# Cutting two experts' weights ahead of the first expert tile and six beside later steps, with self-product norms

## The chip, the cores and the metric

The kernel runs on one core of one Trainium2 chip. The metric is the device time of one execution in microseconds (us); less is better. The names of the engines in the profile are PE (TensorE), PEld (TensorE's weight loads), DVE (VectorE), ACT (ScalarE), POOL (GpSimd) and SP (SyncE, which issues most of the DMAs); a trailing q marks an engine's sequencer.

## The reference, cut to what matters

64 graphs of 128 nodes with 256 features: 8192 tokens in all. A graph layer with a residual, then a mixture of 8 experts, each token going to its top 2.

```python
x = x + norm_adj @ (layernorm(x) @ weight) + bias            # adjacency 128 x 128, weight 256 x 256
xt = layernorm(x)
logits = xt @ Wg + bg                                        # 8 experts
top_vals, top_idx = top_k(logits, 2); gate = softmax(top_vals)
for each expert e:                                           # W1, W3: 256 x 512, W2: 512 x 256
    y += gate[:, e] * ((silu(xt @ W1[e]) * (xt @ W3[e])) @ W2[e])
x = x + y
```

## The kernel before, in words

The 8192 tokens are taken as NG = 16 groups of 512 (four blocks of 128). One `step` n handles group n on every engine. Each engine has its own program in order; semaphores join them. A step's work on a group is: statistics and normalisation (`statistics1`, `inverse`, `normalise1`), the graph layer on PE (`z`, then `gnn`), the residual and second norm (`residual`, `normalise2`), the split of the normalised rows into a high and a low f16 half (`high_parts` on ACT, `low_parts` on POOL), their transposition (`turn_rows`, `take_rows`), the router's logits (`router`), the top 2 on DVE (`route`), the place of each token in its expert's list (`picks_before` on PE, `places` on DVE), and the scatter of the rows to a DRAM array `routed`, sorted by expert (`scatter` on POOL: 8 indirect DMAs a group). `high_parts` of group n waits until the scatter of group n-2 has landed, because both use the same buffer `rows[par]`.

The expert half works on tiles of 256 rows: each reads its rows back from `routed` transposed, makes 48 matmuls with W1 and W3 (line 1337), SiLU on ACT, the product and its two halves on ACT and DVE (lines 620, 1082, 610, 1068), 24 matmuls with W2 (line 1309), the scaling (line 1105), and an indirect DMA that adds the rows to the output (line 545). A matmul in f32 is replaced by three f16 ones, so each weight is needed as a high and a low f16 half: high = f16(w * scale) on ACT, low = w * scale - high on DVE. A weight "piece" is 128 x 1024; an expert has three. The scale comes from the largest column norm over all the weights (`norm`, `scales`).

Steps 0 to 5 (LEAD = 5) have no tiles; I call them the lead. In steps 0 to 4 ACT squares the 24 pieces (line 683, `square_weights`) and PE sums them with a matrix of ones (line 1273, `sum_squares`); step 4 takes the norm and the scales. In steps 4 and 5 ACT and DVE cut all 24 pieces (`cut_weights` line 697, `low_weights` line 963), POOL taking the last low piece of each pair of experts (lines 520, 526). The halves are written in place, each expert's into the room of the one before it, so high pieces wait for low pieces. After step 5 DVE makes the early table from the counts of the first four groups (`early_table`: which 9 tiles are whole already, line 995 is the last write of `tile_weights`). Then steps 6 to 15 ("tiles") each do one group and two tiles, step 16 ("end") two tiles, and the other tiles follow. SP issues a group's output store and the load of the group two further on (line 403) when that group's residual is done, and in steps 0 to 2 the six weight loads of the next pair of experts behind them.

The functions that order all this are `lead_step` and `step` of each engine. In a "tiles" step PE does `gnn_products(n)`, then tile a, waits for the second part of a's hidden product, does `finish(n-1)` (turn rows, router), then tile b. DVE does residual(n), statistics, tile a, route, tile b.

Of the kernel before, what the change touches and what calls it, by code (L numbers as in the profile page):

```python
# [41 lines left out]
def build(nc, x, adj, gnn_w, gnn_b, wg, bg, w1, w3, w2, out):  # L42
# [33 lines left out]
    SQUARES, CUTS = 4, 4  # L76
    PAIR = 2
    assert HC * D == PIECE and PAIR * SQUARES == E and PAIR * CUTS == E
# [4 lines left out]
    CUT_IN = {SQUARES: (0, 1), SQUARES + 1: (2, 3)}  # L83
    assert LEAD == SQUARES + 1

    DVE_PIECES = 5

    LOW_MADE = {0: DVE_PIECES - 1, 1: DVE_PIECES, 3: DVE_PIECES + 1, 4: DVE_PIECES + 2, 5: DVE_PIECES + 3}
# [4 lines left out]
    DOWN = (5, 7)  # L93
    TURN = 6
# [6 lines left out]
    with ExitStack() as ctx:  # L101
# [22 lines left out]
        bias_row = sb("bias_row", [1, 3, D], F32)  # L124
# [12 lines left out]
        weights = sb("weights", [P, (E + 1) * SLOT], F32)  # L137
        halves = weights[:, :].bitcast(F16)

        shared = sb("shared", [P, 3 * HC * TILE], F32)  # L140
        squares = shared[:, :].bitcast(BF16).rearrange("p (k w) -> p k w", k=PAIR)
        assert PAIR * SLOT == 6 * HC * TILE
# [49 lines left out]
        tile_tmp = sb("tile_tmp", [P, 4, NTP], F32)  # L192
# [8 lines left out]
        silu = sb("silu", [P, 2, TILE], F32)  # L201
        hid = shared[:, 0:HC * TILE].rearrange("p (c s) -> p c s", c=HC)

        hh = shared[:, HC * TILE:].bitcast(F16).rearrange("p (i a c s) -> p i a c s", i=2, a=2, c=HC)
        y = sb("y", [P, 2, 2, D], F32)
        target = sb("target", [P, 2, 2], U32)
# [12 lines left out]
        x_loaded = [sem(f"x_loaded{i}") for i in range(2)]  # L219
        w_loaded = [sem(f"w_loaded{i}") for i in range(SQUARES)]  # L220
# [50 lines left out]
        squares_act = sem("squares_act")  # L271
# [7 lines left out]
        w_low_pool = sem("w_low_pool")  # L279
        w_scaled_pool = sem("w_scaled_pool")  # L280
# [24 lines left out]
        def phase1_steps(step, between, recount):  # L305

            for n in range(SQUARES):
                step(n, n % 2, "squares")
            step(SQUARES, SQUARES % 2, "scales")
            for n in range(SQUARES + 1, LEAD + 1):  # L310
                step(n, n % 2, "cut")
# [23 lines left out]

        def is_first(n, k=1):
            return isinstance(n, int) and n < k
# [4 lines left out]
        def y_bank(i, par, c):  # L342


            return bank[TURN if is_last(i) and c == 0 else DOWN[par]][:, c * D:(c + 1) * D]

# [3 lines left out]
        def _(sp):  # L350
# [11 lines left out]
            def load_weights(n):  # L362

                for e in range(n * PAIR, (n + 1) * PAIR):
                    for j, (w, c) in enumerate(((w1, KC), (w3, KC), (w2, HC))):
                        at = (e + 1) * SLOT + j * PIECE
# [7 lines left out]
            load_weights(0)  # L374

# [20 lines left out]
            def step(n, par, kind):  # L396
                if kind != "end":
# [4 lines left out]
                    if not (isinstance(n, int) and n + 2 >= NG):  # L402
                        sp.dma_start(xg[:, par, :, :], tokens_in[bass.ds((n + 2) * (G * P), G * P), :].rearrange(
                            "(t p) d -> p t d", p=P)).then_inc(x_loaded[par], 16)
                if kind == "squares" and n + 1 < SQUARES:
                    load_weights(n + 1)
# [1034 lines left out]
```

## Time and profile before

| | us |
|---|---|
| median of 3 runs (853.17 to 859.49) | 856.5 |
| the profiled execution's own time | 856.92 |
| its span | 855.0 |
| PE busy | 741.9 (87%) |
| DVE busy | 542.7 (63%) |
| ACT busy | 437.9 (51%) |
| POOL busy | 425.8 (50%) |

The span is the profiled execution from its first to its last instruction; 1.92 us of the time lie around it. The page's row of PE in 40 slices of 21.4 us is `5687352698989999999887999999999999999991`: the fourth to eighth slice (64 to 171 us) are the ones in which PE has least to do, and from the ninth on it is busy nearly throughout, the ninth, twentieth and twenty-first slices excepted.

### The profile page before, as it was taken

Reading aid. Unit: us, or ns where it says so; the run is one execution under the profiler, and the core shown is the slowest. Engines: PE = TensorE matmul, PEld = TensorE weight load, DVE = VectorE, ACT = ScalarE, POOL = GpSimd, SP = SyncE. Lnnn points to the kernel's source line nnn. Section 1 sums busy time; section 2 is a strip of 40 time slices with the busy share of each in tenths; the row PEclk is TensorE's granted clock in tenths of the full one; section 3 lists DMA queues with packets and bytes.
Section 4 is the critical chain, followed back from the end, with each engine's and each line's share of the span. In section 5 each row is a group of like instructions: output and inputs, shape, how many; then the busy total and the mean of one; then the engine's idle time right before and its main releaser. Section 6 shows DMA issues by size and latency. Waiting matters only on the chain. (4 is left out here: it accounts for less than half of the span.)

```text
span 855.0 us, 22863 instructions
## 1 busy us (share of the span) xinstructions
PE 741.9 (87%) x6457; PEld 631.4 (74%) x6462; DVE 542.7 (63%) x1911; ACT 437.9 (51%) x1027; POOL 425.8 (50%) x431
## 2 busy tenths in 40 slices
PE   5687352698989999999887999999999999999991
PEld 4455142586778888788776888888888888888881
DVE  4555586775777778877664566556656655665561
ACT  3768856374657666667632444344434434443430
POOL 2156556276668666667664444344334434433442
PEclk9799655898999999999989999999999999999997
DMA  7984302355555456545446554554455445445532
GB/s 237 316 288 138 100 9 92 88 156 85 114 138 140 111 117 127 126 115 126 94 97 142 76 72 55 72 75 64 60 75 74 55 71 75 62 63 75 74 44 31
DMA packets 149676, 88.28 MB, mean 103 GB/s; under 512 B 100209, under 2 KB 141298, under 8 KB 149618
## 3 DMA queue, kind: packets, MB, share of 16 engines
q1 hardware_dynamic: 122866, 51.08, 25.6%
q0 software_dynamic: 26752, 36.46, 23.7%
q8 instruction: 32, 0.52, 0.3%
q14 instruction: 26, 0.21, 0.1%
HBM read 21.89 MB, written 47.00 MB: 81 GB/s over the span
## 5 line engine op out<-in xcount | busy, mean ns | idle before, releaser
L1337 PE MATMUL bank<-xt,weights 128*128 128x256 f16 x3408 | 391.8, 275 | 4.4 <-DVE shared L1082 4.4
L1337 PEld LDWEIGHTS bank<-xt,weights 128*128 x3408 | 334.6, 99 | 47.9 <-issue 5.3
L545 POOL DMA_INDIRECT out_dram<-y,target x142 | 222.0, 1564 | 283.7 <-DVE y L1105 241.5
L620 ACT ACTIVATE silu<-bank,silu_scale 128x256 f32<-128x256 f32 x284 | 133.9, 472 | 196.6 <-PE bank L1337 175.5
L1309 PE MATMUL bank<-weights,shared 128*128 x1704 | 197.7, 273 | 0.9 <-DVE shared L1068 0.3
L1309 PEld LDWEIGHTS bank<-weights,shared 128*128 128x128 f16 x1704 | 165.8, 98 | 22.6 <-issue 3.2
L610 ACT CAST shared<-shared 128x256 f16<-128x256 f32 x284 | 113.4, 399 | 92.0 <-DVE shared L1082 91.7
L509 POOL DMA_INDIRECT routed<-rows,slot_index x128 | 127.2, 993 | 48.8 <-issue 48.8
L1082 DVE SCALAR_TENSOR_TENSOR shared<-bank,up_scale,silu 128x256 f32<-128x256 f32 x284 | 131.7, 481 | 24.6 <-ACT silu L620 21.5
L1068 DVE TENSOR_TENSOR shared<-shared 128x256 f16<-128x256 f32 x284 | 132.9, 468 | 15.8 <-ACT shared L610 2.5
L1062 DVE CAST target<-staged 128x2 uint32<-128x2 int32 x71 | 12.2, 172 | 147.2 <-DMA out_dram<-y,target 147.2
L1220 PE MATMUL bank<-gw_sb,zt 128*128 128x256 f32 x256 | 81.3, 445 | 0.0
L481 POOL TENSOR_TENSOR rows<-xn,rows 128x256 f16<-128x256 f32 x64 | 46.9, 948 | 67.0 <-ACT rows L670 67.0
L1105 DVE TENSOR_SCALAR y<-bank,gate 128x256 f32<-128x256 f32 x142 | 62.1, 479 | 8.7 <-PE bank L1309 8.7
L1220 PEld LDWEIGHTS bank<-gw_sb,zt 128*128 128x128 f32 x256 | 48.2, 209 | 13.4 <-issue 2.2
L843 DVE TENSOR_TENSOR h<-bank,xg 128x256 f32<-128x256 f32 x64 | 26.5, 418 | 41.4 <-PE bank L1220 41.4
L1218 PE MATMUL bank<-bias,ones 3*128 3x256 bf16 x64 | 18.7, 292 | 39.2 <-ACT zt L641 36.4
L1203 PE MATMUL bank<-adj_t,xn 128*128 128x128 f32 x256 | 43.0, 308 | 3.5 <-ACT xn L602 3.5
L1203 PEld LDWEIGHTS bank<-adj_t,xn 128*128 128x128 f32 x256 | 40.7, 220 | 6.1 <-issue 3.6
L1218 PEld LDWEIGHTS bank<-bias,ones 3*128 3x128 bf16 x64 | 5.9, 92 | 52.7 <-ACT zt L641 38.2
L641 ACT COPY zt<-bank 128x256 f32<-128x256 f32 x64 | 22.8, 366 | 38.7 <-PE bank L1203 38.1
L659 ACT ACTIVATE xn<-h,shift,inv_std 128x256 f32<-128x256 f32 x64 | 35.3, 592 | 5.5 <-DVE shift L833 5.5
(143 smaller groups left out, 574.0 us busy)
## 6 DMA issues: line engine op xcount, KB each, us to landing
weights<-in_L_ffn_W_dram SPq DMA_DIRECT2D x24, 512.0 KB, 7.7
xg<-in_x_dram SPq DMA_DIRECT2D x16, 512.0 KB, 5.1
out_dram<-h SPq DMA_DIRECT2D x16, 512.0 KB, 3.3
out_dram<-y,target POOLq DMA_INDIRECT x142
routed<-pad_rows SPq DMA_DIRECT2D x8, 264.0 KB
routed<-rows,slot_index POOLq DMA_INDIRECT x128
xt<-routed SPq DMA_TRANSPOSE x71, 3.8
xr<-routed SPq DMA_DIRECT2D x71, 8.0 KB
```

Of the source, the lines that this page charges most:

```text
L481: nc.gpsimd.tensor_tensor(rows16[:, par, t, D:2 * D], xn2[:, par, t, :], rows16[:, par, t, 0:D], ALU.subtract).then_inc(low_ready, 1)
L509: pool.indirect_dma_start(routed, bass.IndirectOffsetOnAxis(ap=slot_index[:, par, k, t:t + 1], axis=0), rows[:, par, t, :], None).then_inc ...
L545: pool.indirect_dma_start(out, bass.IndirectOffsetOnAxis(ap=target[:, par, c:c + 1], axis=0), y[:, par, c, :], None, compute_op=ALU.add).t ...
L610: nc.scalar.copy(hh[:, par, 0, hc, :], hid[:, hc, :]).then_inc(hid_high, 1)
L620: nc.scalar.activation(silu[:, hc % 2, :], bank[hc][:, 0:TILE], ACT.Silu, scale=silu_scale[:, 0:1]).then_inc(silu_ready, 1)
L1068: nc.vector.tensor_tensor(hh[:, par, 1, hc, :], hid[:, hc, :], hh[:, par, 0, hc, :], ALU.subtract).then_inc(hid_low, 1)
L1082: nc.vector.scalar_tensor_tensor(hid[:, hc, :], bank[hc][:, TILE:2 * TILE], up_scale[:, 0:1], silu[:, hc % 2, :], ALU.mult, ALU.mult).then ...
L1105: scaled = nc.vector.tensor_scalar(y[:, par, c, :], y_bank(i, par, c), gate[:, par, c:c + 1], None, ALU.mult)
L1203: mm = nc.tensor.matmul(bank[t % 2][:, c * P:(c + 1) * P], xn[:, par, t, c * P:(c + 1) * P], adj_t[:, :], start=True, stop=True)
L1220: mm = nc.tensor.matmul(o, zt[:, t % 2, c * P:(c + 1) * P], gw_sb[:, c, :], start=False, stop=(c == KC - 1))
L1309: mm = nc.tensor.matmul(y_bank(i, par, c), hh[:, par, a, hc, c * P:(c + 1) * P], halves[:, bass.ds(w + ((4 + b) * PIECE + hc * D), D)], st ...
L1337: mm = nc.tensor.matmul(bank[hc][:, side * TILE:(side + 1) * TILE], halves[:, bass.ds(w + ((2 * side + a) * PIECE + k * HID + hc * P), P)] ...
```

## The change

Norms: ACT no longer squares. PE multiplies each 128 x 128 block of the weights, read as bf16 from the upper halves of the f32 words, with itself, 48 products for a pair of experts, all summed in one bank; DVE takes the diagonal, and one matmul with ones sums it. Cutting: the place of the halves is no longer fixed; two free slots stand ahead of the weights (`weights` has E + 2 slots), and pieces are cut in the order in which the early table's tiles use the experts, so the addresses are loaded from a table into registers, two on ACT and two on DVE for each piece. The first pair (six pieces on ACT, six on DVE) is cut in step 5, behind the early table, which moves into step 5; the other three pairs are cut in steps 6 to 9. POOL cuts nothing. Each of the first 9 tiles waits on PE for its expert's low halves. Loads: groups 2 and 3 are loaded into `shared`, right behind the first two pairs of weights, and groups 4 and 5 as soon as groups 0 and 1 are stored. The lead steps of PE and ACT are also written in another order, and `gnn` uses four banks there.

```diff
+        def cut_behind(n):
+            return n - LEAD if n - LEAD < PAIRS else None
+        def cut_beside(n):
+            return n - (LEAD + 1) if 0 < n - (LEAD + 1) < PAIRS else None
@@ SP
             load_weights(0)
+            load_ahead(2, 0)
+            load_weights(1)
+            load_ahead(3, 1)
...
+                    m = n + 4 if n < 2 else n + 2
+                    if (n < 2 or n >= 4) and m < NG:
+                        sp.dma_start(xg[:, par, :, :], tokens_in[m * (G * P):(m + 1) * (G * P), :].rearrange(
                             "(t p) d -> p t d", p=P)).then_inc(x_loaded[par], 16)
-                if kind == "squares" and n + 1 < SQUARES:
-                    load_weights(n + 1)
+                if n + 2 < PAIRS:
+                    load_weights(n + 2)
@@ ACT
+            def high_weights(q, pieces):
                 for piece in pieces:
...
+                    if piece == 0 and q == 0:
+                        act.wait_ge(scale_ready, 1)
+                        act.wait_ge(order_ready, 1)
+                    if k >= FREE:
+                        act.wait_ge(w_low, (k - FREE) * 3 + j + 1)
+                    to = act.value_load(cut_to[0:1, k:k + 1], ...)
+                    source = act.value_load(cut_from[0:1, k:k + 1], ...)
+                    nc.scalar.activation(halves[:, bass.ds(to + j * 2 * PIECE, PIECE)],
+                                         weights[:, bass.ds(source + j * PIECE, PIECE)],
                                          ACT.Identity, scale=w_scale[:, 0:1]).then_inc(w_high, 1)
@@ ACT lead_step
+                if last:
+                    act.wait_ge(norm_ready, 1)
+                    nc.scalar.activation(norm[:, 2:3], norm[:, 1:2], ACT.Sqrt).then_inc(root_ready, 1)
...
+                if last:
+                    high_weights(0, (0, 1, 2))
+                    root(n + 1, 0, stats1_ready, std1_ready)
+                    high_weights(0, (3, 4, 5))
+                    normalise1(n + 1, 1 - par)
+                else:
+                    take_z(n + 1, 0)
+                    take_z(n + 1, 1)
                 root(n, 1, stats2_ready, std2_ready)
...
                 normalise2(n, par)
@@ ACT step, "tiles"
                         take_z(n, 3)
+                    if cut_beside(n):
+                        high_weights(cut_beside(n), (2, 3))
                     if not is_first(n, LEAD + 2):
                         normalise2(n - 1, 1 - par, range(2))
                     if n + 1 < NG:
                         root(n + 1, 0, stats1_ready, std1_ready)
+                    if cut_beside(n):
+                        high_weights(cut_beside(n), (4, 5))
                     load_silu(n - (LEAD + 1))
...
+                    if cut_behind(n):
+                        high_weights(cut_behind(n), (0, 1))
@@ DVE
+            def last_lead_step(n, par):
+                largest()
+                route(n - 2, par)
+                scales()
+                places(n - 2, par)
+                early_table()
+                residual(n, par, range(0, 2))
+                low_weights(0, (0, 1))
+                statistics1(n + 1, 1 - par)
+                residual(n, par, range(2, G))
+                take_rows(n - 1)
+                low_weights(0, (2, 3))
+                inverse(n + 1, 0, std1_ready, norm1_ready)
+                low_weights(0, (4, 5))
+                inverse(n, 1, std2_ready, norm2_ready)
@@ DVE step, "tiles"
                         inverse(n + 1, 0, std1_ready, norm1_ready)
+                    if cut_beside(n):
+                        low_weights(cut_beside(n), (2, 3, 4, 5))
                     tile(*early(n, par, 0), before_y=lambda: take_rows(n - 1))
                     route(n - 1, 1 - par)
                     tile(*early(n, par, 1), midway=lambda: places(n - 1, 1 - par))
+                    if cut_behind(n):
+                        low_weights(cut_behind(n), (0, 1))
@@ DVE early_table
                 counted(1, SUM, 0)
+                cut_order()        # 13 small operations, the last gives order_ready
+                lying()            # 3 small operations
@@ PE
+            def square_weights(q):
+                pe.wait_ge(w_loaded[q], 48 * PAIR)
...
+                for e in range(q * PAIR, (q + 1) * PAIR):
+                    for b in range(SLOT // P):
+                        at = (e + FREE) * SLOT + b * P
+                        mm = nc.tensor.matmul(bank[SUM][:, b % 4 * P:(b % 4 + 1) * P], tops[:, at:at + P],
+                                              tops[:, at:at + P], start=False, ...)
+            def lead_step(n, par):
+                if n == LEAD:
+                    sum_diagonal()
+                gnn(n, 0); z(n, par, 2); gnn(n, 1); z(n, par, 3); gnn(n, 2)
+                if not is_first(n):
+                    turn_rows(n - 1, 1 - par, 0)
+                if not is_first(n, 2):
+                    picks_before(n - 2, par)
+                if n == LEAD:
+                    pe.wait_ge(sum_taken, 1)
+                    counts(ROUTED, SUM)
+                gnn(n, 3)
+                if 1 <= n <= PAIRS:
+                    square_weights(n - 1)
+                if not is_first(n):
+                    turn_rows(n - 1, 1 - par, 1)
+                    router(n - 1, 0)
+                if n < LEAD:
+                    z(n + 1, 1 - par, 0)
...
@@ PE tile
+                if is_first(i, EARLY):
+                    pe.wait_ge(w_low, 3 * min(i + 1, E))
```

## Rows read from the trace of the kernel before

**Rows 1.** Busy time by stretch: start:end, length, then busy time (instructions) by engine.

```profile
94.00:112.00 18.00, 1.65 (x20) 1.36 (x20) 14.44 (x17) 14.05 (x16) 6.70 (x4) 0.53 0.06 23
...
187.00:218.50 31.50, 27.62 (x230) 22.77 (x229) 18.58 (x77) 17.47 (x41) 21.24 (x25) 0.89 0.53 119
218.50:246.00 27.50, 24.64 (x225) 20.50 (x223) 22.31 (x97) 17.01 (x41) 19.20 (x21) 1.00 0.57 122
246.00:271.50 25.50, 24.74 (x229) 20.99 (x227) 18.72 (x78) 17.46 (x41) 16.07 (x20) 1.00 0.56 122
```

**Rows 2.** Groups of instructions (busy us, mean ns), ACT before 161 us, DVE from 94.

```profile
L697 ACT ACTIVATE weights<-weights,w_scale 128x1024 f16<-128x1024 f32 x24 | 26.1, 1138 | 15.5 <-DVE weights L963 8.3 <-POOL weights L526 6.0 <-DVEq L955 1.3
L683 ACT ACTIVATE shared<-weights 128x1024 bf16<-128x1024 f32 x24 | 23.9, 1047 | 0.0
...
L963 DVE SCALAR_TENSOR_TENSOR weights<-weights,w_scale 128x1024 f16<-128x1024 f32 x20 | 28.9, 1488 | 6.7 <-ACT weights L697 6.5
```

**Rows 3.** Timeline, start us, us, engine, line: one run of low pieces on DVE.

```profile
96.04 4.87 DVE L963 SCALAR_TENSOR_TENSOR weights<-weights,w_scale 128x1024 f16<-128x1024 f32 x4 [1.28 <-ACT weights L697]
```

**Rows 4.** Timeline of the lead: first and last scatter issues, the ACT that waits.

```profile
49.41 1.11 POOL L509 DMA_INDIRECT routed<-rows,slot_index  x1 [0.87 <-issue]
...
64.06 0.71 ACT L670 CAST rows<-xn 128x256 f16<-128x256 f32 x2 [4.74 <-DMA routed<-rows,slot_index]
...
68.96 1.05 POOL L509 DMA_INDIRECT routed<-rows,slot_index  x1 [0.97 <-issue]
...
77.93 0.96 POOL L509 DMA_INDIRECT routed<-rows,slot_index  x1 [0.30 <-issue]
...
81.37 0.71 ACT L670 CAST rows<-xn 128x256 f16<-128x256 f32 x2 [4.01 <-DMA routed<-rows,slot_index]
...
86.39 1.05 POOL L509 DMA_INDIRECT routed<-rows,slot_index  x1 [0.57 <-issue]
```

**Rows 5.** Timeline: a wait for tokens in the lead, and transposes at both clocks.

```profile
74.38 1.41 DVE L824 BATCH_NORM_STATS2 stats<-xg 128x6 f32<-128x256 f32 x4 [3.42 <-DMA xg<-in_x_dram]
...
90.28 1.06 PE L1233 MATMUL bank<-ident,rows 128*128 128x128 f16 x16
...
126.12 1.91 PE L1233 MATMUL bank<-ident,rows 128*128 128x128 f16 x16
```

**Rows 6.** Timeline from step 5 to the first tile: table on DVE, PE's waits.

```profile
146.53 0.39 PE L1218 MATMUL bank<-bias,ones 3*128 3x256 bf16 x1 [9.33 <-ACT zt L641]
...
150.92 0.22 DVE L971 TENSOR_TENSOR upto<-up_to,whole 128x64 f32<-128x64 f32 x1
...
153.62 0.17 DVE L1021 TENSOR_TENSOR first<-first,expert_tmp 128x8 f32<-128x8 f32 x1
...
155.95 0.19 PE L1259 MATMUL bank<-picks,before 128*128 128x32 bf16 x1 [4.46 <-DVE picks L887]
...
161.32 6.42 PE L1337 MATMUL bank<-xt,weights 128*128 128x256 f16 x48
```

**Rows 7.** Line 1290, PE's register loads: duration ns min/median/max.

```profile
L1290 PEldq FUSED_REGOPS  x164: 46/151/165, 157.8 to 832.6; - x164
L1290 PEldq TENSOR_LOAD <-tile_weights x142: 296/307/1082, 157.3 to 832.1; - x142
```

**Rows 8.** Timeline of steps 7 to 9: PE's tile start, DVE around it, PE's waits.

```profile
196.66 0.61 PE L1233 MATMUL bank<-ident,rows 128*128 128x128 f16 x8 [2.79 <-POOL rows L481]
...
217.06 5.40 PE L1337 MATMUL bank<-xt,weights 128*128 128x256 f16 x48
...
219.68 0.16 DVE L833 SCALAR_TENSOR_TENSOR shift<-mean_var,inv_std 128x4 f32<-128x4 f32 x1
...
220.25 0.86 DVE L1082 SCALAR_TENSOR_TENSOR shared<-bank,up_scale,silu 128x256 f32<-128x256 f32 x2
...
242.56 0.26 PE L1218 MATMUL bank<-bias,ones 3*128 3x256 bf16 x1 [1.60 <-DVE h L843]
```

**Rows 9.** Timeline of PE, one tile's 48 matmuls behind an idle time.

```profile
462.88 7.15 PE L1337 MATMUL bank<-xt,weights 128*128 128x256 f16 x48 [4.38 <-DVE shared L1082]
```

More of the change, by code:

```diff
@@ L93, in build @@
     DOWN = (5, 7)
+    LEAD_GNN = (2, 3, 5, 6)
     TURN = 6
@@ L191, in build @@
         tile_expert = sb("tile_expert", [P, NTP], F32)
-        tile_tmp = sb("tile_tmp", [P, 4, NTP], F32)
+        tile_tmp = sb("tile_tmp", [P, 5, NTP], F32)
+        has = sb("has", [P, E], F32)
+        has_to = sb("has_to", [P, E], F32)
+        rank = sb("rank", [P, 3, E], F32)
+        kth = sb("kth", [P, E, E], F32)
+        order = sb("order", [P, E], F32)
+        slots = sb("slots", [P, E + FREE], F32)
+        cut_to = sb("cut_to", [P, E], I32)
+        cut_from = sb("cut_from", [P, E], I32)
+        lies_at = sb("lies_at", [P, E], F32)
+        next_at = sb("next_at", [P, E], F32)
         expert_tmp = sb("expert_tmp", [P, 2, E], F32)
@@ L305, in phase1_steps @@
         def phase1_steps(step, between, recount):
[L307 to L311, printed above, removed]
+            for n in range(LEAD + 1):
+                step(n, n % 2, "lead")
             between()
@@ L450, in _ @@
             nc.gpsimd.memset(rows[:, :, :, D:ROW], 0.0)
+            for k in range(FREE):
+                nc.gpsimd.memset(slots[:, k:k + 1], float(k * 2 * SLOT))
+            nc.gpsimd.memset(next_at[:, E - 1:E], 0.0)
             steps.link(nc.gpsimd.memset(pad_rows[:, :, :], 0.0))
@@ L1209, in gnn @@
                 pe.wait_ge(zt_ready, n * G + t + 1)
-                if not (is_first(n) and t < 2):
+                if n > LEAD:
                     pe.wait_ge(h1_done, n * G + t - 1)
+                elif not is_first(n):
+                    pe.wait_ge(h1_done, (n - 1) * G + t + 1)
                 if is_first(n) and t == 0:
@@ L1400, in step, with lead_step @@
                 else:
[L1401 to L1413 removed]
+                    lead_step(n, par)
+            def lead_step(n, par):
+                if n == LEAD:
+                    sum_diagonal()
+                gnn(n, 0)
+                z(n, par, 2)
+                gnn(n, 1)
+                z(n, par, 3)
+                gnn(n, 2)
+                if not is_first(n):
[8 more added lines that the diff above has]
+                    square_weights(n - 1)
+                if not is_first(n):
+                    turn_rows(n - 1, 1 - par, 1)
+                    router(n - 1, 0)
+                if n < LEAD:
+                    z(n + 1, 1 - par, 0)
+                if not is_first(n):
+                    router(n - 1, 1)
+                if n < LEAD:
+                    z(n + 1, 1 - par, 1)
+            z(0, 0, 0)
+            z(0, 0, 1)
+            phase1_steps(step, lambda: None, lambda: counts(COUNTED, TURN))
             tiles_after(pe, tile, {MID - 1: lambda: pe.wait_ge(tiles_ready, 3)})
```

261 lines of the change are left out of this document (114 added, 147 removed).

## The prediction

> **What bounds the kernel now.** I read the page's slices of PE first: from 171 us on it has hardly a free slice, and between 64 and 171 us its slices hold fours to eights. So the time has two parts: a lead that ends when PE starts the first tile, at 161.3 us [rows 6], and a PE-bound rest of 855.0 - 161.3 = 693.7 us. Anything that brings the first tile forward counts in full; anything that makes PE wait behind it counts in full too. In the table by stretch, 94 to 112 us shows the price of the cuts: PE is busy for 1.65 of 18 us while DVE and ACT are busy for 14 [rows 1]. An ordinary later step is 25.3 us long with PE busy for 24.7 of 25.5 and DVE for 18.7 [rows 1]; steps 7 and 8 take 31.5 and 27.5 [rows 1].
>
> ACT squares 24 pieces in 23.9 us and cuts 24 in 26.1 (1.14 each); DVE's 20 low pieces average 1.49 but a run with POOL issuing only DMAs needs 4.87 for four, 1.22 each [rows 2, 3].
>
> **The lead.** Removed: the 24 squares on ACT (about 6 us a step in steps 1 to 4), and from steps 4 and 5 eighteen high pieces, and all but six low ones. That is not the gain, because behind them stands POOL. Eight scatters of a group are issued 1.27 us apart (68.96 to 77.93 for seven gaps) [rows 4], and the cast of the group two further on waits for their landing: ACT starts it at 81.37 after 4.01 us of waiting, and the next scatter begins at 86.39 [rows 4]. That loop is 86.39 - 68.96 = 17.4 us a group, nothing in it is removed but one square (1.05 us) between two casts, and the new order keeps the loop. I take 17.4.
>
> Start of the loop: the first scatter starts at 49.41 [rows 4]. Ahead of it ACT's squares go, and the wait of DVE for tokens, which is 3.42 us a step in a row that repeats four times [rows 5]; I cost the moved token loads at nothing more, since SP issues them early and the weights they stand behind are all asked for by step 1. PE gets 48 self products a pair instead of 12 wide sums. No row has them; the nearest are the 16 transposes, also 128 x 128 and 16 bit, 1.06 us at the full clock and 1.91 at half: 0.066 and 0.12 each [rows 5], so 3.2 to 5.8 us a pair. I take 3.2 and credit nothing for the sums that go, since that stretch runs mostly at the full clock. In steps 1 and 2 they stand ahead of `turn_rows` and so on the path. Net I put the first scatter at 46.5, 3 us earlier (bounds 45 and 50).
>
> Then: third scatter at 46.5 + 2 x 17.4 = 81.3; the cast of group 4 comes 81.37 - 68.96 = 12.4 later, 93.7. In step 5 PE's `picks_before` stands behind `turn_rows(4, 0)`, which needs two low parts (1.8) and its own 1 us; with the picks and `places` another 1.7: the early table starts at 98.2. The fourth group's scatters, about 93.7 + 5 + 9.8, land near 111 and are not last. The table: the fifteen clean operations from 150.92 to 153.79 take 0.19 us each [rows 6]; the new one has 38 (20, 13 and 3 for the order, 2 in `located`), 7.3 us. It ends at 105.5.
>
> Behind it on DVE, all of it ahead of `normalise2(5)`, which ACT must do before it takes z of step 6: residual and statistics of two groups, rows, two inverses, 6.6 us, and six low pieces, 6 x 1.22 = 7.3. ACT's highs run beside them from the order on and are not last. Then 2.1 for `normalise2`. Then PE's four `gnn` with a cold start: 161.32 - 146.53 = 14.8, less the 4.46 us in which they waited for the table and route [rows 6], 10.3. Six pieces also load two registers each. One load is 0.31 + 0.15 us on PE's sequencer [rows 7], where a busy PE hides it; on DVE no row has it, so a piece's two cost between nothing and 0.92 us. I take 0.25 exposed, because each stands behind a 1.22 us operation that can cover it. 1.5 for six. Sum: 105.5 + 6.6 + 7.3 + 2.1 + 10.3 + 1.5 = 133.3, so **the first tile comes 28 us earlier**.
>
> The Trainium skill (DMA: Bandwidth & Descriptors, "Latency and other measured facts") gives a register load a floor of about 600 ns. The trace has 307 ns at the median, so the measurement decides; by the page's figure two would be an estimated 1.2 us a piece, and, exposed on all 24 pieces, (1.2 - 0.25) x 24 = 23 us more than I take.
>
> **What comes back in steps 6 to 9.** Six, six, four and two pieces go to steps 7, 8, 9 and 6, on ACT and on DVE. DVE's share of step 8 becomes 22.3 + 7.3 = 29.6 of 27.5 us [rows 1].
> - The four "beside" pieces stand between `inverse(n+1)` and tile a on DVE. Tile a waits on PE for the first of them. In step 8 PE starts tile a at 217.06, and DVE's inverse ends at 219.84 [rows 8]: with 1.22 and its loads the piece is ready at 221.2, so PE stands still for 4.2 us. DVE's first hidden product, at 220.25 [rows 8], comes 5 to 6 us later; PE has 7.9 us of matmuls to cover it, so I add 0.3. Together 4.5 us in steps 8 and 9.
> - In step 7 PE stands still for POOL anyway, 2.79 us at 196.66 and two smaller waits, and then runs at half clock [rows 8, 1]; the later tile a takes the place of that wait. 1 us.
> - An idle time of 4.38 us costs the clock too: the tile behind it takes 7.15 us instead of 5.40 [rows 9, 8], 1.75, in steps 8 and 9.
> - The two "behind" pieces hold ACT's `take_z` and DVE's `residual` of the next step for about 1 us after steps 6 and 7. After step 8 the mid table already holds PE up by 1.60 us [rows 8], so 2.4 of pieces and 0.6 for two more table operations count in full: 3.
>
> 1 + 1 + 1 + 2 x (4.5 + 1.75) + 3 = 18.5 us. POOL loses its four cuts in the lead, which frees nothing: the loop of scatters holds it.
>
> The Trainium skill (TensorE: Matmul & The Clock Gate, "What's actually happening") calls 1.2 GHz the default, which activity lifts and idleness brings back. By that rule the new stalls at the head of tile a cost more than their length; the trace agrees with 7.15 against 5.40 us.
>
> **The sum:** -28.0 + 18.5 = -9.5 us, against the profiled execution's own 856.92 (0.4 above the median of the runs shown): 847.4, so 847 us.
>
> **Rivals.**
> 1. The cuts cost less than I say and the gain is larger. For: DVE has 6.8 us free in an ordinary step [rows 1], and PE's stall in step 7 may swallow the pieces whole. If the lead's loop starts at 45 and tails run 3.5 us shorter, the first tile is at 128, and with 12 instead of 18.5 in the later steps the time is 836. Against: the wait for the low piece is written into tile a. 0.17.
> 2. PE's self products run at the slow figure (strided reads, half clock): 0.12 us or more each, 5.8 a pair. Steps 1 and 2 lose 2.6 each, the loop starts at 50, and step length is then set by PE beside POOL: 5 us, 852. For: ACT's squares kept pace with 12 wide matmuls, and now PE waits twice on fresh weights. 0.20.
> 3. **Slower:** the register loads are exposed. Both engines do load, load, wait, piece, and if their sequencers do not run ahead of the data path each piece costs its 0.92 us on top, on the engine that is last. In the lead 6 x 0.67 = 4 more, beside 3 x 4 x 0.92 = 11, behind 3 x 2 x 0.92 = 5.5: 868 us, 1.3% slower. It decides from about 0.8 us a piece on. For: the loads stand directly ahead of each piece, and DVE is full in steps 7 and 8. Against: PE hides the same loads in all 142 tiles' halves [rows 7]. 0.13.
>
> **How the numbers follow.** My forecast has 0.50. Its own range is 840 to 856, from the bounds of the first scatter and half the stalls; a little more than half of it lies under 848. About 1%, 8.6 us, is what a measurement of this kernel can tell from no change. Faster: 0.28 of the forecast and rival 1, 0.45. Same: 0.20 of the forecast and rival 2, 0.40. Slower: rival 3 and 0.02 of tail, 0.15. The range takes in rival 1, rival 2 and the near side of rival 3: 834 to 864.
>
> **What would show it.** The first matmul of line 1337 (by its new number) near 133; scatters of the lead still 17.4 us apart; self products at 0.066 us; the early table over about 7.3 us; in steps 8 and 9 a wait of PE of about 4 us at the head of tile a, named as a low piece on DVE, with a low clock behind it; DVE's pieces 1.2 to 1.5 us apart. Wrong: scatters closer together, which would mean that the landing is not the bound; pieces 2.1 us apart, which is rival 3; or PE's tile a starting without a wait.

## The result and the profile after

The changed kernel takes 862.19 us (median of 20 runs, 857.97 to 868.03) where the one before takes 856.09 (20 runs, 852.22 to 859.81): a ratio of 1.007, 95% interval 1.0047 to 1.0092. It is 0.7% slower. The forecast was 847 us, 1.1% faster. The time lies in the stated range of 834 to 864; the sign is wrong.

The profiled execution of after took 858.38 us (span 856.1), 3.8 below its own median, so the trace shows only 1.1 us of difference in span where the medians show 6.1. The same code varies: a kernel below that has steps 6 to 9 word for word (fewer self products) took 141.8 us for them in its profile, after 136.3. So times are compared by ratio, and the traces are read for single waits.

PE's timeline of after (start us, us, engine, line, count, idle before it in brackets):

```profile
133.76 5.40 PE L1404 MATMUL bank<-xt,weights 128*128 128x256 f16 x48
...
153.35 0.26 PE L1273 MATMUL bank<-bias,ones 3*128 3x256 bf16 x1 [1.46 <-issue]
165.69 8.15 PE L1404 MATMUL bank<-xt,weights 128*128 128x256 f16 x48 [6.31 <-issue]
...
189.17 0.26 PE L1273 MATMUL bank<-bias,ones 3*128 3x256 bf16 x1 [1.25 <-issue]
201.67 7.25 PE L1404 MATMUL bank<-xt,weights 128*128 128x256 f16 x48 [6.47 <-issue]
...
233.06 0.37 PE L1273 MATMUL bank<-bias,ones 3*128 3x256 bf16 x1 [5.00 <-DVE h L840]
243.16 7.00 PE L1404 MATMUL bank<-xt,weights 128*128 128x256 f16 x48 [5.40 <-issue]
```

Line 1404 is the 48 matmuls of a tile with W1 and W3, line 1273 the first matmul of `gnn`. The first tile starts at 133.76 instead of 161.32 [rows 6]; the forecast said 133.3. All that is gained there, 27.6 us, goes again: from there to the end before needs 693.7 us and after 722.3. Tile a of steps 7, 8 and 9 now starts behind 6.31, 6.47 and 5.40 us of idle PE, where before it started behind none of that size [rows 8], and its 48 matmuls then take 8.15, 7.25 and 7.00 us, against 5.40 for the first.

The stretches of steps 6 to 9 in after (from one store of h1 to the next, columns as in [rows 1]):

```profile
133.80:160.30 26.50, 22.12 (x202) 18.44 (x200) 21.98 (x82) 19.16 (x39) 17.91 (x25) 1.00 0.49 123
160.30:196.10 35.80, 27.54 (x225) 22.19 (x225) 26.70 (x83) 23.83 (x47) 23.61 (x25) 0.86 0.44 106
196.10:238.30 42.20, 28.87 (x226) 22.81 (x226) 31.58 (x106) 26.61 (x52) 20.90 (x22) 0.85 0.39 83
238.30:271.70 33.40, 27.44 (x236) 22.62 (x237) 24.11 (x81) 19.04 (x42) 14.80 (x18) 0.88 0.34 86
```

From one store's issue to the next, step 7 takes 35.8 us (before 31.5), step 8 42.1 (27.8), step 9 33.4 (25.3), and step 6 25.0 (24.9): 26.9 us more by the stores, of 28.6 in all; 0.9 lies ahead of step 6's store and 0.9 behind step 9. DVE is busy for 31.58 of 42.2 us in step 8, so no engine is full. Something waits.

The low pieces on DVE (line 963), at tile a of step 8 and then as a group, and the register loads ahead of them on DVE's sequencer (duration min/median/max ns):

```profile
197.66 0.16 DVE L830 SCALAR_TENSOR_TENSOR shift<-mean_var,inv_std 128x4 f32<-128x4 f32 x1
200.18 1.28 DVE L963 SCALAR_TENSOR_TENSOR weights<-weights,w_scale  x1 [2.36 <-ACT weights L703]
201.71 1.28 DVE L963 SCALAR_TENSOR_TENSOR weights<-weights,w_scale  x1 [0.25 <-issue]
203.21 1.28 DVE L963 SCALAR_TENSOR_TENSOR weights<-weights,w_scale  x1 [0.22 <-issue]
```

```profile
L963 DVE SCALAR_TENSOR_TENSOR weights<-weights,w_scale x24 | 31.3, 1305 | 17.4 <-issue 11.1 <-ACT weights L703 6.3
```

```profile
L960 DVEq TENSOR_LOAD <-cut_to x24: 298/306/946, 104.5 to 244.7; - x24
L960 DVEq FUSED_REGOPS  x24: 183/190/206, 105.4 to 245.0; - x24
```

```profile
193.89 2.35 ACT L703 ACTIVATE weights<-weights,w_scale  x2 [0.82 <-issue]
```

The profile puts the 2.36 us down to ScalarE's high pieces, but the two that are needed first were done at 196.24 (last row), ahead of the inverse. In the 2.36 us DVE's sequencer has the two loads: they start at 197.7 and 198.7, and what belongs to the second ends at 199.8.

The inverse ends at 197.82, the first piece runs at 200.18, and PE's tile a starts at 201.67, as that piece ends. 24 pieces carry 17.4 us of idle time ahead of them; in the kernel before, four pieces ran in one 4.87 us [rows 3]. The four pieces beside tile a of step 8 now lie 1.50 us apart, with 0.22 to 0.25 idle between them; the first has 2.36.

### The profile page after: what moved, and what is told of

Same layout as the page of the kernel before. It is cut to its first block and busy times, and to the rows that moved or that the text cites. A ratio compares the mean times of both kernels' runs of the same rounds, so it can differ in the third digit from the quotient of the medians.

```text
span 856.1 us, 23500 instructions
## 1 busy us (share of the span) xinstructions
PE 737.9 (86%) x6607; PEld 635.9 (74%) x6608; DVE 546.3 (64%) x1938; ACT 417.8 (49%) x1003; POOL 411.1 (48%) x426
## 5 line engine op out<-in xcount | busy, mean ns | idle before, releaser
L1404 PEld LDWEIGHTS bank<-xt,weights 128*128 x3408 | 336.5, 99 | 69.5 <-issue 25.3
L1373 PE MATMUL bank<-weights,shared 128*128 x1704 | 197.7, 273 | 0.8 <-issue 0.4
L1106 DVE TENSOR_TENSOR shared<-shared 128x256 f16<-128x256 f32 x284 | 130.9, 461 | 16.0 <-ACT shared L629 2.5
L1100 DVE CAST target<-staged 128x2 uint32<-128x2 int32 x71 | 12.2, 171 | 141.9 <-DMA out_dram<-y,target 141.8
L1255 PE MATMUL bank<-adj_t,xn 128*128 128x128 f32 x256 | 40.6, 292 | 8.2 <-ACT xn L621 8.2
L1255 PEld LDWEIGHTS bank<-adj_t,xn 128*128 128x128 f32 x256 | 37.8, 204 | 10.4 <-ACT xn L621 4.8
L840 DVE TENSOR_TENSOR h<-bank,xg 128x256 f32<-128x256 f32 x56 | 22.9, 414 | 31.4 <-PE bank L1275 31.3
L963 DVE SCALAR_TENSOR_TENSOR weights<-weights,w_scale x24 | 31.3, 1305 | 17.4 <-issue 11.1
```

The costliest lines, as they stand in the source:

```text
L1106: nc.vector.tensor_tensor(hh[:, par, 1, hc, :], hid[:, hc, :], hh[:, par, 0, hc, :], ALU.subtract).then_inc(hid_low, 1)
L1255: mm = nc.tensor.matmul(bank[t % 2][:, c * P:(c + 1) * P], xn[:, par, t, c * P:(c + 1) * P], adj_t[:, :], start=True, stop=True)
L1373: mm = nc.tensor.matmul(y_bank(i, par, c), hh[:, par, a, hc, c * P:(c + 1) * P], halves[:, bass.ds(w + ((4 + b) * PIECE + hc * D), D)], st ...
L1404: mm = nc.tensor.matmul(bank[hc][:, side * TILE:(side + 1) * TILE], halves[:, bass.ds(w + ((2 * side + a) * PIECE + k * HID + hc * P), P)] ...
```

## The experiments

Three theories for what comes back behind the first tile. **A**: the place of the low piece, behind DVE's statistics and inverse, makes tile a wait. **B**: the pieces' own work, wherever it stands. **C**: the register loads ahead of each piece. A batch is a row of pieces that DVE does together: four "beside" tile a, ahead of it, and two "behind" tile b. The head of a tile is the start of its 48 matmuls. All kernels start from after unless said; ratios are against the kernel before on the same chip, with the 95% interval in brackets.

**No later cuts.** `high_weights` and `low_weights` of steps 6 to 9 are left out (the halves of six experts are never made), PE waits for two experts' pieces only, and the tiles of the other six read the second expert's halves, as many matmuls as before:

```diff
-                    if cut_beside(n):
-                        low_weights(cut_beside(n), (2, 3, 4, 5))
...
-                    pe.wait_ge(w_low, 3 * min(i + 1, E))
+                    pe.wait_ge(w_low, 3 * min(i + 1, PAIR))
```

> The changed kernel without the cuts of steps 6 to 9: three pairs of experts are not cut at all, and their tiles read the second expert's halves, so only the first two experts' tiles are computed as the reference has them. Whoever holds that all the time lost after the first tile comes from those 18 pieces (theory A, B and C alike) expects the first tile unmoved at 133.8 us and the rest of the kernel back at the 693.7 us of before: 133.8 + 693.7 + 2 = 829 to 832 us. If POOL, which comes out of the lead without a pause, or the clock loses the time whatever DVE does, the time stays above 845.

Measured 833.04 us, 0.9687 (0.9637 to 0.9737). So the pieces of steps 6 to 9 with their loads cost 3.8%, 33 us, and the lead alone is worth 27 us. Even so, its steps 7 to 9 take 86.6 us by the stores, against 84.5 before: 2 us come back with no piece at all.

**Fixed addresses.** Both engines' pieces take their addresses as constants, which holds only where the table's order is that of the experts' numbers; nothing is loaded:

```diff
-                    to = dve.value_load(cut_to[0:1, k:k + 1], ...)
-                    source = dve.value_load(cut_from[0:1, k:k + 1], ...)
+                    to = k * 2 * SLOT
+                    source = (k + FREE) * SLOT
```

> The changed kernel with the addresses of the pieces written as constants, in the order 0 to 7 that these inputs' table gives, so without the 48 register loads. Theory C (the loads are what costs): before the first piece of a batch DVE stood still for 2.4 us and between pieces for 0.25; without them the head of tile a comes 2 us earlier in three steps, the lead 2 to 3 us earlier, and shorter idle times keep the clock up: 10 us faster than the changed kernel, 852. Theory A (PE waits for a piece that stands behind the residual and the statistics in DVE's order) and theory B (DVE simply has too much work) expect 3 to 5 us, 858, and PE's waits of 4 us at the head of tile a left in place.

Measured 843.09 us, 0.982 (0.9772 to 0.9868): 2.5% under after, 21 us, for 96 loads (24 pieces, two loads, two engines; the 48 above are one engine's). That is more than any theory had said, C's own too. Its tile heads and its pieces at step 8's:

```profile
157.53 6.95 PE L1404 MATMUL bank<-xt,weights 128*128 128x256 f16 x48 [3.78 <-issue]
...
188.73 6.71 PE L1404 MATMUL bank<-xt,weights 128*128 128x256 f16 x48 [3.74 <-issue]
...
225.69 6.99 PE L1404 MATMUL bank<-xt,weights 128*128 128x256 f16 x48 [3.31 <-issue]
```

```profile
187.17 0.16 DVE L830 SCALAR_TENSOR_TENSOR shift<-mean_var,inv_std 128x4 f32<-128x4 f32 x1
187.25 4.87 DVE L963 SCALAR_TENSOR_TENSOR weights<-weights,w_scale 128x1024 f16<-128x1024 f32 x4
```

The gap of 2.36 us is gone and four pieces take 4.87. What is left at the heads, 3.3 to 3.8 us, is about the 4.2 that the forecast put there.

**VectorE alone fixed.** ScalarE still loads.

> VectorE's low pieces have their addresses as constants (so they hold the experts in the order of their numbers, not the table's); ScalarE still loads registers for its high pieces. Theory C on VectorE alone: what stood ahead of the tiles was VectorE's loads, so the whole gain of the kernel with both fixed (843) is here, 843 to 846, and the waits at the three tile heads read 3.3 to 3.8 us. Theory C on both: ScalarE's first high piece of a batch starts 1.5 to 2 us later with its loads, and the low piece behind it too: 850 to 855, waits of 5 us. Theory B (the load of VectorE's work itself, 18 pieces of 1.2 us): as after, 858 to 862.

Measured 849.27 us, 0.989 (0.9845 to 0.9934), between C's two forms: VectorE's loads are worth 1.8% (1.007 to 0.989), ScalarE's 0.7% (0.989 to 0.982, a difference barely outside the two intervals' noise). The heads wait 11.7 us in three, 10.8 with both fixed, so ScalarE's loads cost mostly elsewhere: PE's waits ahead of the next step's `gnn` come to 4.5 us in three, 1.3 with both fixed. There the "behind" high pieces stand ahead of `take_z`. At tile a of step 8 PE waits 4.29 us, against 6.47 in after and 3.74 with both fixed: of the 2.7 us that the loads add there, 2.2 are VectorE's.

**Loads twice.** Each of the two `value_load` lines stands twice, on both engines.

> Each piece loads both its registers twice over, four loads in place of two, on both engines. If every load at a batch's head costs what the first two do there (0.75 + 0.19 and 0.85 + 0.19 us), a head grows by 2.0 us on each engine, and three tile heads, three others and the lead add 3 x (2.0 + 1) + 3 x 2 + 4 = 19 us: 877. If only the first two loads of a batch are slow and the rest take 0.3 + 0.19 + 0.02, a head grows by 1.0 and between pieces, where the 1.2 us of the running one can no longer cover four loads, 1.0 us a piece: 18 pieces, of which the ones beside a tile count in part, 3 x 1.5 + 8 = 12 us: 870 to 873. If the loads are hidden and cost nothing, no change: 861 to 863.

Measured 898.79 us, 1.0487 (1.0443 to 1.053), 4.2% over after and more than each theory said. DVE's pieces in the lead:

```profile
110.50 1.28 DVE L967 SCALAR_TENSOR_TENSOR weights<-weights,w_scale  x1 [2.70 <-issue]
113.25 1.28 DVE L967 SCALAR_TENSOR_TENSOR weights<-weights,w_scale  x1 [1.47 <-issue]
...
121.84 1.28 DVE L967 SCALAR_TENSOR_TENSOR weights<-weights,w_scale  x1 [2.72 <-issue]
124.57 1.28 DVE L967 SCALAR_TENSOR_TENSOR weights<-weights,w_scale  x1 [1.44 <-issue]
```

In after the same gaps are 1.45, 0.39, 1.49 and 0.23. Two more loads add 1.25 at a head, and the spacing goes from 1.50 to 2.73: 0.61 us a load, on a record of 0.30. The load's 0.30 and the register operation's 0.19 account for 0.5 of it; a sequencer assertion of 0.02 and small gaps for the rest. At tile a of step 8 PE waits 9.13 us, but DVE's own four loads are not what grew. DVE stands there:

```profile
227.78 0.18 DVE L831 RECIPROCAL inv_std<-std 128x4 f32<-128x4 f32 x1 [2.98 <-ACT std L613]
228.00 0.16 DVE L832 SCALAR_TENSOR_TENSOR shift<-mean_var,inv_std 128x4 f32<-128x4 f32 x1
230.76 1.28 DVE L967 SCALAR_TENSOR_TENSOR weights<-weights,w_scale  x1 [2.60 <-issue]
```

Ahead of the first piece it waits 2.60 us, hardly more than the 2.36 with two loads. The rest is the 2.98 us for ScalarE's root (0.17 in after), which stands behind two high pieces with four loads each: ScalarE's loads reach the tile through DVE's inverse.

**One load a piece.** `source` is a constant, `to` still loaded (which holds only where the table's order is that of the numbers).

> Each piece loads one address (where the halves go) and has the other as a constant, so an engine has one load a piece instead of two; with two the pieces of a batch lie 1.50 us apart and with four 2.73, which is 0.61 us a load and 0.28 beside. Theory C (a load costs its engine 0.61 us of sequencer time, twice the 0.30 of its own record, and is hidden only where a running piece of 1.22 us covers it): one load is covered, pieces 1.22 to 1.28 us apart; what is exposed at a batch's head falls from 1.45 to 0.8 us in the lead; 6 us less in the profiled span than with two, and 850 to 854. If the cost were that of an address in a register and not of the load, 859 to 863.

Measured 854.02 us, 0.996 (0.9938 to 0.9981), as C said (the span, 852.9, is 3.2 us under after's and not 6). The gap at a head in the lead is 0.69 us, and two pieces behind it take 2.48:

```profile
109.08 2.48 DVE L963 SCALAR_TENSOR_TENSOR weights<-weights,w_scale 128x1024 f32 x2 [0.69 <-issue]
```

Put together, with the time as ratio x 856.09, the idle PE ahead of tile a in step 8, the lead's tail from the table's first copy to the first tile, and steps 6 to 9 by the stores (us):

| loads a piece | ratio | time | tile a, step 8 | table to first tile | steps 6 to 9 |
|---|---|---|---|---|---|
| 0 | 0.982 | 840.7 | 3.74 | 31.2 | 124.9 |
| 1 | 0.996 | 852.7 | 5.12 | 33.9 | 131.1 |
| 2 (after) | 1.007 | 862.1 | 6.47 | 37.5 | 136.3 |
| 4 | 1.0487 | 897.8 | 9.13 | 45.5 | 167.6 |

It goes with the number of loads: 12 and 9 us of time for the first and the second load a piece on both engines, and 18 for each of the next two, where no piece covers them any longer.

**Loaded once an expert.** The addresses are loaded at an expert's piece 0 and kept for pieces 1 and 2:

```diff
+                    if j == 0:
+                        dve_at[k] = (dve.value_load(cut_to[0:1, k:k + 1], ...), dve.value_load(cut_from[0:1, k:k + 1], ...))
+                    to, source = dve_at[k]
```

> Each engine loads an expert's two addresses once, ahead of its first piece, and keeps them for the other two pieces: the registers come from the same table, the order of the work stays. Theory C (what a load costs is paid at the head of a batch, where the engine's queue has nothing running to hide it, 2.0 to 2.4 us on VectorE at steps 7 to 9, and about 0.25 us between pieces): the batches that begin with piece 2 of an expert (step 7, the four pieces beside a tile) lose their loads at the head altogether only for that first piece, and meet them again before piece 3, beside a running piece; so three heads drop from 6.3, 6.5 and 5.4 us idle to about 4.2, and the heads of the two-piece batches keep theirs. With 0.25 us gone at 12 of 18 pieces, most off the tile's path, some 3 x 2.2 + 3 x 1 of clock + 2 in the lead: about 850 to 853 against 862. Theory A (what TensorE waits for is the place of the low pieces in the order, whatever the loads cost): no change of the three waits beyond 0.5 us, and 859 to 863.

Measured 852.89 us, 0.9938 (0.9909 to 0.9967): 11 us under after. The three heads wait 11.4 us together, as C said; what stays is up to 1.55 us ahead of an expert's piece 0 inside a batch. The other pieces still have their addresses in registers and follow each other without a gap (two in 2.48 us): it is the load that costs, not an address in a register.

**Loads where the engine waits.** Once an expert, and the loads of a pair ahead of tile a of the step before:

```diff
+            def low_ahead(q):
+                for k in (q * PAIR, q * PAIR + 1):
+                    dve_at[k] = (dve.value_load(...), dve.value_load(...))
```

> Once an expert as before, and the four loads of a pair stand ahead of tile a of the step before their first piece, where VectorE and ScalarE wait for TensorE's first products anyway (3.5 us idle on ScalarE there). Work and order otherwise stay. Theory C (the exposed loads at a batch's head are the loss that the forecast missed): the tiles wait 3.3 to 3.8 us at their heads as in the kernel with constant addresses, and only the lead keeps its 3 to 5 us of loads: first tile at 131 to 133, span 842 to 845. If instructions that take their address from a register are slow by themselves (1.28 us in place of 1.22, or a wait for the register), whatever the loads: 848 to 851, the same as with one load an expert.

Measured 851.2 us, 0.9943 (0.9921 to 0.9964): no gain over loading once, though at tile a of step 8 nothing of the loads is left (`x4` in 4.87 us, as in [rows 3]). The miss is step 6, DVE's timeline:

```profile
137.95 0.17 DVE L1107 COPY staged<-xr 128x2 int32<-128x2 int32 x1 [2.94 <-issue]
```

Four loads held DVE for 2.94 us where it was itself late for the first tile; from store to store step 6 is then 29.5 us (26.7 with loads once). In the traces that takes back half of the 5.4 us that steps 7 to 9 gain (99.9 after 105.3); by ratio nothing is left.

**Step 6's loads moved on.** On DVE one expert's ahead of tile b and one's in its middle.

> As the kernel with loads in the slack, but the four loads of step 6, which there kept VectorE 2.94 us from tile a's first product (DVE was already behind PE), stand later: expert 2's two loads ahead of tile b, expert 3's two in its middle, on ScalarE all four ahead of tile b, where it waits 2.8 us for TensorE. If these 2.9 us were on the path, the step between the stores of groups 6 and 7 falls from 29.5 to 26 or 27 us and the rest stays: span 845 to 846, median 847 to 849. If the step's length came from the pieces themselves and not from the loads, 29 us and no change: 849 to 852.

Measured 848.72 us, 0.9905 (0.9875 to 0.9935); step 6 is 26.6 us. DVE waits 1.09 us for the loads instead of 2.94. With its order from the table intact, this kernel is 1.6% faster than after and 0.9% (8 us) faster than before: the change as it was meant, with its loads placed. Most of that is loading once; the 0.3% between 0.9938 and 0.9905 lies within the two intervals.

**The order.** Four kernels move pieces, for theory A. First, piece 2 behind tile b of the step before, addresses still loaded:

```diff
-                        low_weights(cut_beside(n), (2, 3, 4, 5))
+                        low_weights(cut_beside(n), (3, 4, 5))
...
-                        low_weights(cut_behind(n), (0, 1))
+                        low_weights(cut_behind(n), (0, 1, 2))
```

> The changed kernel with one piece a pair moved: three pieces behind tile b of the step before, three (not four) beside tile a, so that tile a's expert is whole before its step begins. The same work on every engine. Theory A: PE's waits at the head of tile a in steps 7, 8 and 9 (6.3, 6.5, 5.4 us, and about 6 us of half clock behind them) go; against them 1.5 us a step for the longer batch behind tile b: 15 us faster than the changed kernel, 847. Theory B: DVE has the same work, so within 3 us of the changed kernel, 860 to 865, the wait only changes its place. Theory C: the loads stay, so within 4 us.

Measured 865.92 us, 1.0076 (1.0044 to 1.0108), the same as after. Tile a starts without a wait, but PE waits elsewhere; step 7 of this kernel:

```profile
156.52 0.37 PE L1273 MATMUL bank<-bias,ones 3*128 3x256 bf16 x1 [2.49 <-issue]
163.84 5.40 PE L1404 MATMUL bank<-xt,weights 128*128 128x256 f16 x48
...
175.11 0.62 PE L1287 MATMUL bank<-ident,rows 128*128 128x128 f16 x8 [3.25 <-DVE shared L1120]
...
178.56 1.03 PE L1287 MATMUL bank<-ident,rows 128*128 128x128 f16 x8 [2.83 <-POOL rows L519]
```

The 1.46 us ahead of `gnn` and 6.31 at the head have become 8.6 us in three places. The same move with fixed addresses:

> Addresses as constants on both engines (so the halves are of experts in the order of their numbers), and besides the third piece of each batch moved from beside the tile to behind the one before. With the addresses kept in registers this move gave nothing (866). Theory A' (with the loads gone the order decides: the tile waits for piece 3 of the first half, which is now ready earlier): the three waits of 3.3 to 3.8 us at the tile heads fall under 1 us and come back in part at the gnn steps; 833 to 838. Theory B (VectorE's work must fit somewhere before the tile, so whatever is moved comes back as a wait elsewhere): 841 to 846, the same as with fixed addresses alone.

849.78 us, 0.9898 (0.985 to 0.9945), above the 0.982 without the move. Then three places, two pieces each, behind tile b, ahead of tile b and beside tile a:

> The changed kernel with the six pieces of a pair in three places of two: between route and tile b, behind tile b, and before tile a of the next step. The same work. Theory A: no tile waits for its own piece and no batch delays DVE by more than 3 to 4 us, about what PE's queue of matmuls covers: 18 us faster than the changed kernel, 844. Theory B: 860 to 865 as DVE's sum is unchanged. Theory C: three batches instead of two, each with its 2.4 us start, so not faster than the changed kernel.

868.88 us, 1.0117 (1.0068 to 1.0166). And pieces 2 and 3 ahead of `statistics1` and the inverse, on the kernel with its loads in slack:

> As the one with loads in the slack; besides, in steps 7 to 9 VectorE takes pieces 2 and 3 ahead of statistics1 of the next group and its inverse (1.8 + 0.4 us), and ScalarE takes its high pieces 4 and 5 ahead of that group's root. Theory A (the tile's wait is the place of the low piece behind the inverse): the waits of 3.3 to 3.8 us at three tile heads fall to 1 to 2, with 1 us of clock each: 6 to 9 us below the kernel without the move, 834 to 838. Theory B (VectorE's whole work of the step bounds it): the wait moves to the silu or the second tile: within 3 us of it.

858.64 us, 1.0028 (1.0007 to 1.0049), 7 us worse than without the move (851.2). The head waits 3.10 instead of 3.92 us, since the statistics had run in the gaps in which DVE waits for PE's `gnn` and now leave these empty; and ScalarE's root waits 2.96 us for them, with the casts of rows behind it:

```profile
199.98 7.08 PE L1429 MATMUL bank<-xt,weights 128*128 128x256 f16 x48 [3.10 <-issue]
...
211.94 0.62 PE L1312 MATMUL bank<-ident,rows 128*128 128x128 f16 x8 [1.82 <-POOL rows L519]
```

A falls in all four: moving the pieces moves the wait. Without loads, B holds for most of what is left. Steps 6 to 9 take 109.4 us before, 111.8 with no piece, 124.9 with the pieces and no loads, and 136.3 with both: of the 26.9 us that come back, 11.4 are the loads and 13.1 the pieces' own work (from one execution each, with some 5 us between executions of the same code).

**The lead.** Tokens of groups 2 and 3 loaded as before, after the stores of steps 0 and 1:

```diff
-            load_ahead(2, 0)
-            load_ahead(3, 1)
```

> The token loads of groups 2 and 3 are issued as before, after the first and second steps' stores, not at the start. If the lead is bound by the scatter loop on GpSimd and the table behind it (as the trace reads: scatters every 16.1 us, casts that wait 3.7 us for a DMA), the loads only matter where the cast waits for them: first tile 1 to 3 us later and 862 to 865. If the tokens' queue is what the earlier loads had freed, the first tile is 4 to 8 us later and 866 to 870. If the early loads delayed the weights (which the lead's halves need), it is faster: 857 to 860.

868.06 us, 1.0142 (1.0069 to 1.0215), 6 us over after, with an interval that just reaches it; the scatters of group 0 start at 55.51 instead of 47.09, the last group's at 106.90 instead of 96.98, and the first tile at 143.7. So the early loads are worth 10 us of the lead in the trace. Finally the self products, 4 of 24 blocks an expert:

> The norms are taken from 4 of the 24 blocks of an expert (so the scales, and with them the result, are of part of the weights). 40 of a pair's 48 self products go, 40 x 0.061 = 2.4 us of TensorE in each of steps 1 to 4 of the lead. If TensorE's products are on the lead's path, the first tile comes 2.4 us earlier at each of the steps before the scatter loop sets in (steps 1 and 2), 3 to 5 us in all; if the loop of scatters on GpSimd bounds the lead, as the trace reads from its third step on, at most 2.4 us: 859.5 to 862.

862.22 us, 1.0065 (1.0038 to 1.0093), the same as after. 160 of 192 products go and the time does not move: PE's norms are on no path. This is the kernel with the 141.8 us of the first section.

## Why the prediction was wrong, point by point

- **The failed step is the register loads.** The forecast took 0.25 us exposed a piece, 1.5 us for the six in the lead, and for the eighteen behind it only the 0.1 in its 221.2, since "each stands behind a 1.22 us operation that can cover it". Fixed addresses show 21 us for them. Without them the forecast's 845.5 stands against 841 measured, and the sign would have been right. Two errors are in it. The record of 0.31 + 0.15 us [rows 7] was taken for the load's cost; the spacing of pieces shows 0.61 a load. And the cover was assumed for every piece: it exists only inside a batch, where two loads (1.22) beside a 1.22 us piece leave the 0.25. Ahead of a batch's first piece beside a tile stands a 0.16 us operation, and both loads are exposed, 1.34 to 1.49 us in the lead and 2.36 at tile a of step 8; behind tile b it is 0.46 to 0.64. PE's wait of 6.47 at tile a of step 8 is 3.74 without loads, 2.2 for VectorE's two and 0.55 for ScalarE's two, which the forecast did not count at all.
- **The rule and the row.** The Trainium skill (DMA: Bandwidth & Descriptors, "Latency and other measured facts") gives `tensor_load`, the name under which the profile has these loads, a floor of about 600 ns. The forecast set it aside for the 307 ns of the record. The runs agree with the Trainium skill, at 0.61 us a load: the record showed a part of the cost, and a row that shows a duration does not show how soon the next instruction follows.
- **Rival 3** named this mechanism and gave 868 us at a chance of 0.13. Its price for all loads, 20.5 us on top of the forecast's 1.5, stands against 21 measured; it ended 6 us high, mostly because without loads the kernel takes 841 and not 845.5. That its sum fits is in part luck. It had every piece pay its 0.92 us, with pieces 2.1 us apart as its sign; they lie 1.50 apart, a batch's first piece pays up to 2.36, and ScalarE's loads carry 0.7 of the 2.5%. Its argument against, that PE hides the same loads, was no evidence for DVE: PE's sequencer loads beside 48 matmuls.
- **First tile, 133.3 against 133.76**: right by errors that cancel. The table starts at 96.2 instead of 98.2: the third group's scatter starts at 80.88 (forecast 81.3), the cast of group 4 11.4 us behind it (12.4), the table 3.9 behind the cast (4.5). And from the table's start to the tile it takes 37.5 us, where the forecast has 35.1. With fixed addresses it takes 31.2, so its other terms were 2.4 too high and the loads 4.8 too low.

```profile
64.75 1.05 POOL L547 DMA_INDIRECT routed<-rows,slot_index  x1 [2.31 <-issue]
...
80.88 1.05 POOL L547 DMA_INDIRECT routed<-rows,slot_index  x1 [0.77 <-issue]
...
92.28 0.71 ACT L689 CAST rows<-xn 128x256 f16<-128x256 f32 x2 [3.69 <-DMA routed<-rows,slot_index]
...
96.98 1.05 POOL L547 DMA_INDIRECT routed<-rows,slot_index  x1 [0.77 <-issue]
```

- **Scatters closer together.** The forecast named this as a sign that the landing is not the bound. The third and fourth groups' scatters follow 16.1 us after the one before, not 17.4, but the cast at 92.28 still waits 3.69 us for the landing: the bound held, and its loop is shorter. Why the landing comes 1.0 us sooner is not shown.
- **Start of the loop, 46.5**: 47.09. But "nothing more" for the moved tokens was wrong in its reason: they carry the start (55.51 without).
- **Self products, 0.066 us**: 11.9 us for 192, 0.062 each. Rival 2 falls, and by more than its price: they are not on the path at all.
- **PE's slices in the lead** were read as fours to eights; from 64 to 171 us the row has 7, 3, 5, 2 and 6. No term hangs on it.
- **Steps 6 to 9, 18.5 us back**: 26.9 by the stores, 15.5 without loads (124.9 against 109.4), so without them the term was 3.0 too high, and with them it is 8.4 too low. Step 6 was 1 and is 0.1. Step 7 was 2 (1 for the stall, 1 for its "behind" pieces) and is 4.3: the stall does take the place of the waits on POOL, but is 6.31 us long. Step 8 was 9.3 and is 14.4: 6.47 of wait, 1.85 of slower tile, 3.4 more ahead of line 1273 (5.00 against 1.60 [rows 8], forecast 3), 1.38 of "behind". Step 9 was 6.3 and is 8.2: 5.40 and 1.60. The mechanism and the order of its sizes held; the forecast of a wait of 4.2 is right to within 0.9 for the kernel without loads.
- **Clock**: 1.75 us for a tile behind the stall; 2.75, 1.85 and 1.60 measured. The granted clock is 0.85 to 0.88 in these stretches and 1.00 in step 6's. The Trainium skill (TensorE: Matmul & The Clock Gate, "What's actually happening") has idleness bring back the slow clock; the rows agree.
- **Rival 1** (836) had smaller stalls; even with no piece behind the lead the time is 829 by the ratio, so it needed nearly all of them gone.

Open: why VectorE's two loads take 2.36 us at tile a of step 8, with records of 0.75 and 0.85 us, when four take 2.60 at the same place in the kernel with loads twice, with records of 0.30 and 0.31; why one execution of the same code in steps 6 to 9 takes 5 us more than another, and so how the medians' 6.1 us divide between the lead and the steps. A run of the pieces on another engine was not tried.

## What to carry to other kernels

Price a register load by the spacing of the instructions behind it, not by its record, and count it for every engine that has it. Ask what stands directly ahead: in these runs it was hidden only under a longer running instruction of the same engine or a wait that existed anyway, so load once and early, and look whether the engine is itself late where you put it. A wait that is written into the order moves when the order moves; pieces of work that must all be done before a point come back as another wait.

## What the runs showed of the hardware

- A register load costs DVE 0.61 us of its sequence (2 and 4 loads a piece give pieces 1.50 and 2.73 us apart; with 0 and 1 they lie 1.22 and 1.24 apart, the length of the piece), with a median record of 0.30 and records of up to 0.95 at a batch's head.
- Loads on DVE run while the pieces ahead of them do, and are exposed where nothing long runs. In the kernel with its loads a step earlier, the four loads of step 6 kept DVE idle for 2.94 us, ending at 137.95; those of step 7 run from 165.7 to 168.8, under four pieces that take from 164.63 to 169.50, and the operation behind them shows no idle time.
- Self products of stride-two bf16 weights, 0.062 us each, are no slower than dense 128 x 128 transposes (0.066 [rows 5]).
